# Patch stage with v as the stationary operand, and its row normalisations, key spread and reciprocals on ScalarE

### What is the reference?

```python
h = patches @ W + b                         # 768 -> 256
x = layernorm(h)                            # (x - mean) / sqrt(var + 1e-5)
q, k, v = x @ Wq, x @ Wk, x @ Wv            # 16 heads of q, 4 groups of k and v, 16 wide
q, k = rope(q), rope(k)
p = softmax(q @ k.T / sqrt(256))            # per image and head, 64 x 64
h = h + (p @ v) @ Wo
x = layernorm(h)                            # goes into the quantised feed-forward
# then: feed-forward (gate, up, down), two more attention layers with RMS norms, two-of-32 experts
```

### Which lines change?

In the patch stage, the product with v takes v as the stationary operand and gives the attention already transposed; a second product with a block of ones gives the denominators in the same layout. ScalarE takes their logarithm and exponential, VectorE refines the reciprocal by one step and multiplies. Both normalisations of rows go to ScalarE, with scale and bias per row, which GpSimd prepares with two more small operations each. The spread of k goes to ScalarE. The rope's sum is one operation instead of two, there and in the layer stage. The order of work within a step changes on TensorE, ScalarE and VectorE.

```diff
         def mix(n, s):                                  # TensorE
...
-                for pair in range(8):
-                    img, t = pair // 4, pair % 4
-                    at = pair * 2 * (HD + 1)
-                    mm = pe.matmul(ao[:, at:at + 2 * (HD + 1)], probsT[:, s, t, img * P:(img + 1) * P],
-                                   v_diag[:, s, img, t % 2].rearrange("p g d -> p (g d)"), start=True, stop=True)
+                for img in range(2):
+                    for t in range(4):
+                        cols = slice(img * P, (img + 1) * P)
+                        pe.matmul(ao[32 * t:32 * t + 32, cols], v_diag[:, s, img, t % 2], probsT[:, s, t, cols], start=True, stop=True)
+                for t in range(4):
+                    mm = pe.matmul(ao[32 * t:32 * t + 32, 2 * P:4 * P], ones[:, :], probsT[:, s, t], start=True, stop=True)
                 mm.then_inc(pv_done, 1)
-            def transpose_attn(n, s):
...
             def step(t, i, s, has, late):                # TensorE
                 if has(3):
                     scores(t - 3, 1 - s)
+                if has(1):
+                    transpose_x(t - 1, 1 - s)
                 if has(0):
                     embed(t, s, i)
-                if has(1):
-                    transpose_x(t - 1, 1 - s)
-                if has(4):
-                    transpose_attn(t - 4, s)
+                if has(2):
+                    transpose_qk(t - 2, s)
                 if has(3):
                     transpose_probs(t - 3, 1 - s, 0)
                 if has(1):
                     project(t - 1, 1 - s)
                 if has(3):
                     transpose_probs(t - 3, 1 - s, 1)
-                if has(2):
-                    transpose_qk(t - 2, s)
...
+            def normalise(n, s):                         # ScalarE
+                wait_for(act, front_pool, POOLF * (n + 1))
+                wait_for(act, xt_done, n - 1)
+                nc.scalar.activation(xn[:, s], h_all[:, n], ACT.Identity, bias=below[:, s], scale=rstd[:, s]).then_inc(xn_ready, 1)
+            def final(n, s):
+                wait_for(act, final_rstd, 4 * (n + 1))
+                nc.scalar.activation(x_all[:, n], h_all[:, n], ACT.Identity, bias=below2[:, s], scale=rstd2[:, s]).then_inc(final_steps, 1)
-            def keep_aT(n, s):
...
+            def spread_k(n, s):
+                half = GROUPS * HD
+                wait_for(act, scores_done, 2 * (n - 1))
+                for rl in range(2):
+                    for par in range(2):
+                        ins = nc.scalar.activation(k_diag[rl * half:(rl + 1) * half, s, :, par],
+                                                   xq[0:half, 2 * P:3 * P].rearrange("p (g k) -> p g k", g=2),
+                                                   ACT.Copy, scale=k_mask[0:half, par:par + 1])
+                ins.then_inc(kd_ready, 1)
+            def invert(n, s):
+                wait_for(act, pv_done, n + 1)
+                nc.scalar.activation(log_den[:], ao[:, 2 * P:4 * P], ACT.Ln).then_inc(inv_steps, 1)
...
+                nc.scalar.activation(near_inv[:], log_den[:], ACT.Exp, scale=-1.0).then_inc(inv_steps, 1)
             def step(t, i, s, has, late):                # ScalarE
                 if has(2):
                     spread_v(t - 2, s)
-                if has(3):
-                    exponent(t - 3, 1 - s, 0)
+                if has(4):
+                    invert(t - 4, s)
                 if has(1):
                     keep_xT(t - 1, 1 - s)
                 if has(3):
+                    exponent(t - 3, 1 - s, 0)
                     exponent(t - 3, 1 - s, 1)
-                if has(4):
-                    keep_aT(t - 4, s)
+                if has(5):
+                    final(t - 5, 1 - s)
+                if has(2):
+                    keep_qT(t - 2, s)
+                    spread_k(t - 2, s)
                 if has(3):
                     keep_probsT(t - 3, 1 - s, 0)
                     keep_probsT(t - 3, 1 - s, 1)
-                if has(2):
-                    keep_qT(t - 2, s)
+                if has(0):
+                    normalise(t, s)
...
                 nc.gpsimd.tensor_tensor(rstd[:, s], small[:, s], half_neg, ALU.pow).then_inc(front_pool, 1)
+                nc.gpsimd.tensor_tensor(below[:, s], mean_var[:, s, 0:1], minus[:], ALU.mult).then_inc(front_pool, 1)
+                wait_for(pool, front_pool, POOLF * n + 3)
+                nc.gpsimd.tensor_tensor(below[:, s], below[:, s], rstd[:, s], ALU.mult).then_inc(front_pool, 1)
...
-                for e in range(2):                       # VectorE, rope; the same edit in the layer stage
-                    nc.vector.tensor_tensor(qk[:, s, :, e], by_cos[:, :, e], by_sin[:, :, 1 - e], ALU.add).then_inc(rope_steps, 1)
+                nc.vector.tensor_tensor(qk[:, s], by_cos[:], by_sin[:, :, ::-1], ALU.add).then_inc(rope_steps, 2)
...
             def divide(n, s):                            # VectorE
...
+                wait_for(dve, inv_steps, 2 * (n + 1))
+                nc.vector.tensor_tensor(close[:], ao[:, 2 * P:4 * P], near_inv[:], ALU.mult).then_inc(norm_steps, 1)
...
+                nc.vector.scalar_tensor_tensor(minus_inv[:], close[:], 2.0, near_inv[:], ALU.subtract, ALU.mult).then_inc(norm_steps, 1)
...
+                nc.vector.tensor_tensor(aT[:, s].rearrange("p a g q -> p g a q"), ao[:, 0:2 * P].rearrange("p (g a q) -> p g a q", g=2, a=2),
+                                        minus_inv[:].rearrange("p (g a q) -> p g a q", g=2, a=2), ALU.mult).then_inc(at_ready, 1)
...
             def step(t, i, s, has, late):                # VectorE
                 if has(0):
                     beside(t)
+                if has(3):
+                    soften(t - 3, 1 - s)
                 if has(4):
                     divide(t - 4, s)
-                if has(3):
-                    soften(t - 3, 1 - s)
                 if has(0):
                     front(t, s)
                 if has(5):
                     final(t - 5, 1 - s)
                 if has(1):
                     rope(t - 1, 1 - s)
-                if has(2):
-                    spread_k(t - 2, s)
-                if has(0):
-                    normalise(t, s)
                 if has(4):
                     residual(t - 4, s)
```

More of the change, by code:

```diff
@@ L235, in patch_phase @@
         v_rows = sb("v_rows", [P, 2, GROUPS * HD])
-        v_diag = sb("v_diag", [P, 2, 2, 2, 2, HD + 1])
+        v_diag = sb("v_diag", [P, 2, 2, 2, 2 * HD])
+        ones = sb("ones", [P, 2 * HD])
         probs = sb("probs", [P, 2, 4, 2 * P])
-        rden = sb("rden", [P, 16])
-        attn = sb("attn", [P, 2, 2, P])
+        log_den, near_inv, close = sb("log_den", [P, 2 * P]), sb("near_inv", [P, 2 * P]), sb("close", [P, 2 * P])
+        minus_inv = sb("minus_inv", [P, 2 * P])
         aT = sb("aT", [P, 2, 2, 2, SEQ])
@@ L246, in patch_phase @@
         small2 = sb("small2", [P, 2, 1])
+        below, below2 = sb("below", [P, 2, 1]), sb("below2", [P, 2, 1])
+        minus = sb("minus", [P, 1])
         raw = sb("ffn_raw", [P, 3, FC * D])
@@ L276, in patch_phase @@
         scores_done, exp_done = sem("scores_done"), sem("exp_done")
-        pv_done, norm_steps = sem("pv_done"), sem("norm_steps")
-        at_done, at_ready, y_done, out_steps = sem("at_done"), sem("at_ready"), sem("y_done"), sem("out_steps")
+        pv_done, inv_steps, norm_steps = sem("pv_done"), sem("inv_steps"), sem("norm_steps")
+        at_ready, y_done, out_steps = sem("at_ready"), sem("y_done"), sem("out_steps")
         FRONT = 3
-        POOLF = 2
+        POOLF = 4
         ROPE = 5
@@ L375, in mix @@
                 wait_for(pe, at_ready, n)
-                for pair in range(8):
-                    img, t = pair // 4, pair % 4
-                    at = pair * 2 * (HD + 1)
-                    mm = pe.matmul(ao[:, at:at + 2 * (HD + 1)], probsT[:, s, t, img * P:(img + 1) * P],
-                                   v_diag[:, s, img, t % 2].rearrange("p g d -> p (g d)"), start=True, stop=True)
-                mm.then_inc(pv_done, 1)
-            def transpose_attn(n, s):
[L384 to L387, removed]
+                for img in range(2):
[4 more added lines that the diff above has]
+                    mm = pe.matmul(ao[32 * t:32 * t + 32, 2 * P:4 * P], ones[:, :], probsT[:, s, t], start=True, stop=True)
+                mm.then_inc(pv_done, 1)
             def output(n, s):
@@ L448, in spread_v @@
                         nc.scalar.copy(
-                            v_diag[par * SEQ:(par + 1) * SEQ, s, img, :, par, 0:HD],
+                            v_diag[par * SEQ:(par + 1) * SEQ, s, img, :, par * HD:(par + 1) * HD],
                             v_rows[img * SEQ:(img + 1) * SEQ, s, par * 32:par * 32 + 32].rearrange("p (j d) -> p j d", j=2),
@@ L473, in exponent @@
                 nc.scalar.activation(part, part, ACT.Exp, scale=scale).then_inc(exp_done, 1)
+            def invert(n, s):
```

(44 more changed lines are left out.)

### Where does the old version spend its time?

How to read it: one execution, slowest core, us unless ns; L and a number is a source line. 1 busy time by engine, 2 the same in 40 slices (tenths; PEclk the granted TensorE clock), 3 DMA queues, 4 the chain that set the end, 5 groups by cost and what they waited for, 6 DMA issues and landing times. The chain is left out here.

```text
span 1221.2 us, 28747 instructions
## 1 busy us (share of the span) xinstructions
PE 1092.7 (89%) x8047; PEld 776.4 (64%) x8047; DVE 997.0 (82%) x3190; ACT 681.1 (56%) x1706; POOL 327.2 (27%) x1026
## 2 busy tenths in 40 slices
PE   6999999999789999920499999999999999899998
PEld 4788878888654444400388655555555555799997
DVE  4899999999747769989643699999999998777774
ACT  1444343444334359989343378787877777444442
POOL 0124434334100000000000344344444443433330
PEclk9999999999879999965699999999999999799999
DMA  5111111110000014666200010000000000000000
GB/s 206 52 41 40 39 39 39 39 41 23 2 0 1 0 40 175 207 195 209 65 1 0 1 44 0 0 0 1 2 2 0 0 0 1 6 28 26 26 26 31
DMA packets 23721, 50.19 MB, mean 41 GB/s; under 512 B 3536, under 2 KB 8688, under 8 KB 23664
## 3 DMA queue, kind: packets, MB, share of 16 engines
q1 hardware_dynamic: 23520, 48.72, 12.1%
q10 hardware_dynamic: 144, 0.79, 0.2%
HBM read 32.72 MB, written 16.78 MB: 41 GB/s over the span
## 5 line engine op out<-in xcount | busy, mean ns | idle before, releaser
L1894 PE MATMUL down_out<-ffn_down,x_all 128*128 128x256 f32 x312 | 72.2, 393 | 71.3 <-ACT x_all L1878 71.1
L1894 PEld LDWEIGHTS down_out<-ffn_down,x_all 128*128 128x128 f32 x312 | 60.2, 197 | 83.5 <-ACT x_all L1878 72.8
L340 PE MATMUL patch_hy<-patch_w_patch,patch_patches 128*128 128x256 f32 x384 | 97.8, 408 | 7.8 <-DMA patch_patches<-in_patches 7.1
L1157 PE MATMUL layer_pj<-ffn_gate,layer_xT 128*128 128x384 f32 x256 | 99.7, 512 | 1.4 <-ACT layer_xT L1233 1.4
L473 ACT ACTIVATE patch_probs<-patch_probs 128x512 f32<-128x512 f32 x64 | 40.3, 630 | 96.3 <-DVE patch_probs L598 96.3
L340 PEld LDWEIGHTS patch_hy<-patch_w_patch,patch_patches 128*128 128x128 f32 x384 | 75.0, 202 | 23.3 <-DMA patch_w_patch<-in_w_patch 7.1
L1545 PE MATMUL wide_prod<-x_all,ffn_gate 128*128 (+1 forms) x192 | 85.4, 601 | 0.7 <-ACT x_all L1578 0.7
L1545 PE MATMUL wide_prod<-x_all,ffn_up 128*128 (+1 forms) x192 | 82.6, 592 | 0.0
L1239 ACT ACTIVATE layer_probs<-layer_sc 128x512 f32<-128x512 f32 x128 | 69.5, 595 | 1.9 <-PE layer_sc L1179 0.4
L448 ACT COPY patch_v_diag<-patch_v_rows 64x32 f32<-64x32 f32 x128 | 27.9, 218 | 69.0 <-PE patch_ao L379 62.2
L1545 PEld LDWEIGHTS wide_prod<-x_all,ffn_up 128*128 128x128 f32 x192 | 36.5, 190 | 45.9 <-issue 44.5
(11 more groups left out here) (269 smaller groups left out, 2982.5 us busy)
## 6 DMA issues: line engine op xcount, KB each, us to landing
patch_patches<-in_patches SPq DMA_DIRECT2D x32, 384.0 KB, 3.0
up_rows_dram<-wide_magic_x SPq DMA_DIRECT2D x48, 256.0 KB, 2.0
x_all<-up_rows_dram SPq DMA_DIRECT2D x24, 512.0 KB, 4.5
out<-experts_result SPq DMA_DIRECT2D x32, 128.0 KB, 1.7
patch_w_patch<-in_w_patch ACTq DMA_DIRECT2D x1, 768.0 KB, 6.1
patch_ffn_raw<-in_ffn_gate SPq DMA_DIRECT2D x1, 768.0 KB, 6.7
patch_ffn_raw<-in_ffn_up SPq DMA_DIRECT2D x1, 768.0 KB, 8.1
patch_ffn_raw<-in_ffn_down SPq DMA_DIRECT2D x1, 768.0 KB, 9.4
```

The source lines that it names most:

```text
L340: mm = pe.matmul(hy[:, 0:D], patches[:, s, c], w_patch[:, c], start=c == 0, stop=c == PC - 1)
L1157: mm = pe.matmul(pj[:, 0:QKV], xT[:, s, c], w_qkv[late][:, c], start=c == 0, stop=c == KC - 1)
L1894: mm = pe.matmul(out[:, s, 0:D], whole[:, s, c], w_down[:, c], start=c == 0, stop=c == FC - 1)
```

### How fast was the old version?

| what | value |
|---|---|
| median of 3 runs | 1222.26 us (1217.55 to 1223.16) |
| profiled execution: its own time / span | 1223.15 us / 1221.2 us |
| granted TensorE clock, mean of the span | 0.951 |
| busy: PE, DVE, ACT, POOL | 89%, 82%, 56%, 27% |
| 100 to 200 us: PE, DVE, ACT, POOL busy | 97.02, 92.12, 41.68, 41.44 us |
| 420 to 1221 us: PE, DVE, ACT busy | 705.81, 655.36, 518.94 us |

### What did the forecast say?

The prediction took TensorE to bound the patch stage, VectorE close behind; 28 us saved there and 3 us in the layer stage took 1222 us to 1191 us, range 1174 to 1212 us in 8 of 10 cases.

### Did it help?

The edit saved 2.7% of the run time.

| what | value |
|---|---|
| median of 4 runs | 1186.98 us (1184.92 to 1189.37) |
| the kernel before, beside it (4 runs) | 1220.93 us (1217.55 to 1223.16) |
| ratio, 95% interval | 0.9725 (0.9691 to 0.9759): 34 us faster |
| profiled execution: its own time / span | 1185.38 us / 1183.6 us |
| granted TensorE clock, mean of the span | 0.957 |

A forecast was written before the change was run, and what follows sets the result against it.

The forecast's parts named there:

- The sum: Whole kernel: 1222 us less 28 us in the patch stage and 3 us in the layer stage gives 1191 us.
- TensorE bounds the stage, VectorE is close behind and causes TensorE's two waits: Mid patch stage: 10.0 us a tile, VectorE 9.0 busy; TensorE waits briefly for spread keys and the first exponential.
- TensorE gives up 1.0 us of 10.0: Patch stage, per tile: product with v saves about 0.6 us, dropped transposes of the attention rows 0.38 us.
- The product with v waits some 0.3 us for ScalarE: Patch stage: ScalarE's key and query copies precede the probability copies, so this product may wait some 0.3 us.
- The rope's sum falls from 1.04 to 0.49 us by being one operation: Patch stage, VectorE: the rope's sum, 1.04 us a tile, was put at 0.49 us as one operation.
- The period becomes 9.0 us: Middle of the patch stage: time per tile falls from about 10.0 us to about 9.0 us.
- 28 us in the patch stage, 4 us being lost at filling and draining: Patch stage: 32 us over 32 tiles, less some at filling and draining, leaves 28 us saved.
- The layer stage gives 3 us: Layer stage: single rope sum frees 0.16 us of VectorE on 64 tiles, at most 10 us; 3 us counted.
- VectorE stays behind TensorE: Patch stage: VectorE's work falls by 1.6 us a tile, so TensorE still bounds.
- ScalarE's order could make it slower: Patch stage: ScalarE's longer chain delays the product with v over a microsecond more; period 10.4 us, about 1235 us; slower 0.06.

### Why was the prediction nearly right in its time and half right in its reason?

The forecast was 1191 us (1174 to 1212); 1187 us was measured. The main cause is that VectorE bounded the patch stage before, with TensorE's own work 0.6 us a tile behind it: the change relieved VectorE, and then TensorE's shorter work could show. The measure is the period, the time from tile to tile in the middle of the stage. On the kernel before, VectorE's relief alone (normalisations and key spread to ScalarE, rope sum in one operation) took the time from 1219 to 1202 us and the period from 9.70 to 9.11 us, where TensorE was busy for 100.00 of 100 us. The rest of the change took it on to 1187 us and 8.42 us. The other way round it fails: TensorE's shorter product, in the new order of work but with VectorE's old work left in place, took 1241 us, 19 us more than before.

That the total came within 4 us is in part luck. The sum left out the 0.59 us a tile that the relief returned and a shorter draining at the stage's end; it counted 0.31 us a tile of TensorE's saving that did not show, 2.6 us of the layer stage that did not come, and nothing for the 2.1 us given back in between.

Point by point:

- *TensorE bounds the stage, VectorE is close behind and causes TensorE's two waits.* This step failed as the basis of the sum. It saw the waits and then priced only TensorE's work, so the 0.59 us per tile that VectorE's relief returns (9.70 - 9.11) was missing from the sum. The two waits themselves are 0.29 us a tile, half of that (see below the list). VectorE's busy time, put at about 9.0 us a tile, is 9.2 by the forecast's own period of 10.0 us and 8.9 by the true one.
- *TensorE gives up 1.0 us of 10.0.* The work did: from 9.11 us without a wait to 8.42 us with a wait of some 0.38 us (6.0 us over 16 tiles), so 1.07 us of work. The period it left from was 9.70 us and not 10.0: a count of TensorE's records in a window, too low by half a tile, had been taken for the spacing of the tiles.
- *The product with v waits some 0.3 us for ScalarE.* It does, 0.38 us. That is why TensorE's 1.07 us of work shows as 0.69 us.
- *The rope's sum falls from 1.04 to 0.49 us by being one operation.* It fell to 0.49, but not by that: put back in two operations in the changed kernel, the halves took 0.56 us together, with the relief alone the merged sum took 0.79 us in the median, and with the relief taken back each half took 0.63. Most of the saving came with where the sum falls beside GpSimd's operations.
- *The period becomes 9.0 us.* It became 8.42 us: 0.59 from the relief and 0.69 from the rest, 1.28 us in all for 1.0 forecast.
- *28 us in the patch stage, 4 us being lost at filling and draining.* The stage ends 37.9 us earlier. Draining got shorter instead: from the last embedding's sum to the last residual 34.4 us for 40.6. That goes with the new product and order of work: it was 40.7 us with the relief alone and 35.2 us with the relief taken back. The granted clock there was 0.89 for 0.78; with the rope's sum in two it was 0.95 and draining took the same 34.4 us, so the clock is at most a part of it.
- *The layer stage gives 3 us.* It gave 0.4. VectorE's work there fell by 0.16 us a tile, but TensorE is busy for 335.5 of its 347.7 us, and putting the two-part sum back changed neither the stage nor the total.
- *VectorE stays behind TensorE.* It does: 0.43 us more on TensorE, by one product done twice, lengthened the period by 0.43 us. VectorE's softmax, though, is part of the ring of operations that TensorE waits for, and it is close: with only the two normalisations back on VectorE the kernel took 1208 us, with a period of 9.21 us.
- *ScalarE's order could make it slower.* In the change it cost no more than the 0.38 us a tile named above. That the danger is real showed when the same relief was put on the kernel before with one ScalarE row at the end of the step instead of its start: 1275 us for 1202.

The two waits stand in the trace of the kernel before as follows (100 to 261 us; busy, mean ns, idle before and its releaser):

```profile
L369 PE MATMUL patch_sc<-identity,patch_probs 128*128 128x128 f32 x132 | 20.5, 278 | 1.9 <-ACT patch_probs L473 1.4
...
L359 PE MATMUL patch_sc<-patch_k_diag,patch_qT 32*128 32x128 f32 x272 | 12.4, 295 | 2.9 <-issue 2.2 <-DVE patch_k_diag L586 0.5
```

The other half of the 0.59 us is busy time of TensorE, 9.41 us a tile before for 9.11 with VectorE's relief alone. Part of it is the clock: before, the granted TensorE clock stood at its lower level (0.50, 1.2 GHz) from about 124.2 to 127.5 us and from 250.5 to 253.5 us, each time after a wait of 0.31 us before the scores, and the embeddings at 124 and 250 us took 4.54 us each instead of 2.86. The two spacings that fall there are 10.5 us where the others average 9.62, which is 0.08 us of the mean period; with the relief alone the clock read 1.00 from 100 to 280 us. What the rest of the busy time is was not traced.

Patch stage 37.9 us less, 2.1 us given back in the feed-forward stages, 0.4 us less in the layer stage and 1.4 us less behind its last rope make the 37.6 us between the two profiled spans; the medians differ by 34 us. Where the 2.1 us went was not tried, nor was the new order of work alone: the step from 1202 to 1187 us has TensorE's shorter work and the new orders in it together.

### What carries over to other kernels?

Two engines within 0.6 us of each other must both be relieved: here VectorE's relief alone gave 17 us less, TensorE's, with the new order of work, 19 us more, because its new form also loads VectorE, and both together 34 us less. When short waits of the busiest engine are all caused by one other engine, compare the two engines' bounds instead of summing the waits, which here showed 0.29 of 0.59 us; an engine that waits for no other, as VectorE did in the two slower variants of the changed kernel, is the one that bounds. And take the period from the spacing of one operation that occurs once a tile, not from busy shares. Work moved to an idle engine must be put at the place in its order where the reader needs it: the same 0.6 us operation a tile was worth 73 us between two places.

### What did the runs show of the hardware?

**VectorE's sum of two SBUF operands depends on what GpSimd has begun.** Before, the rope's halves took 317 ns at least, 554 in the median and 682 at most, while in the layer stage all lay between 315 and 355. The merged sum took 492 ns in the kernel after and 729 ns in the one with the normalisations back. In time order, first the kernel after, where VectorE starts first and GpSimd's one-column operation takes 0.54 us instead of 0.19, then the other, where GpSimd's was under way:

```profile
155.82 0.49 DVE L600 TENSOR_TENSOR patch_qk<-patch_by_cos,patch_by_sin 128x320 f32<-128x320 f32 x1
155.83 0.54 POOL L185 TENSOR_TENSOR patch_pool_spare<-patch_magic 128x1 f32<-128x1 f32 x1
```

```profile
159.22 0.51 POOL L188 TENSOR_TENSOR patch_ffn_room<-patch_ffn_room,patch_magic 128x192 f32<-128x192 f32 x1
159.30 0.77 DVE L584 TENSOR_TENSOR patch_qk<-patch_by_cos,patch_by_sin 128x320 f32<-128x320 f32 x1
```

The Trainium skill's page "SBUF — State Buffer", section "Who interferes with whom", says that a VectorE instruction with two SBUF inputs contends with a GpSimd instruction that reads SBUF, and that the order of issue decides which of the two blocks. The trace agrees in both orders: 0.54 us for GpSimd's 0.19 in the first, 0.77 us for VectorE's 0.49 in the second.

**Merging the halves saved a fixed cost.** In the layer stage two halves of 160 columns took 324 ns each in the median, the merged 320 columns 493 ns. The Trainium skill's page "VectorE: DVE Perf Modes", section "The TRN2 errata — SBUF-src ops pay a fixed extra latency per instruction", gives (N + 151) / 0.96 ns for an fp32 sum of N columns. The trace agrees: that is 324 and 491 ns.

**A normalisation is dearer on ScalarE than on VectorE.** With scale and bias from a column it took 585 to 601 ns; VectorE's took 413 to 417 ns in the kernel before (and 457 for the first of the two rows with both back on VectorE), and ScalarE's exponential of the same 256 columns with a fixed scale 417 ns. Here it paid all the same: ScalarE was busy for 41.68 of 100 us before, and with both rows back on VectorE the kernel took 21 us more. The Trainium skill's page "ScalarE: Activation LUTs", section "What ACT_TABLE_LOAD costs", gives about 93 ns for each such column operand. The trace agrees: 417 + 2 x 93 = 603 ns, an estimate from that page's figure and the exponential's duration.
